# Four heads of the first tile side by side, the sums of the down matrix before its delta stage, and three turns by DMA

### What is the reference?

```python
q, k, v = (silu(causal_dwconv(h @ W, conv_w)) for W, conv_w in ...)   # 4 heads of 256
beta = sigmoid(h @ W_b)
delta_out = delta_rule_chunkwise(q, k, v, beta)      # chunks of 32, state S of 256x256 for each head
fir_s, fir_l = causal_dwconv(v, 3 taps), causal_dwconv(v, 31 taps)
hid = gelu(concat(h, fir_s, fir_l, delta_out) @ W_fuse1 + b_fuse1)
p = gates(hid @ W_fuse2 + b_fuse2)
x = x + rmsnorm(p0 * fir_s + p1 * fir_l + p2 * delta_out + p3 * v) @ W_o
# feed forward, x again normalized; w_gate, w_up (4096, 1024), w_down (1024, 4096)
weight_quant(w) = clip(round(w / s), -1, 1) * s,  s = mean(abs(w))    # over the whole matrix
act_quant(a) = round(a * 127 / rowmax) * rowmax / 127
z = silu(act_quant(y) @ wq_gate.T) * (act_quant(y) @ wq_up.T)
x = x + act_quant(z) @ wq_down.T
```

### What does the change do?

Three parts. (1) In the first tile the steps go over all four heads at once: two more sets of work buffers stand in memory that is free then, the PSUM banks are shared by two heads each. (2) All sums of the down matrix are made by VectorE, eleven of them before the first delta stage (two between the projections' copies), five inside it through one buffer; in the preparation six of ten diagonal matrices are built after the gate matrix has been scaled, not between its sums. (3) Input (tiles 1 to 7), delta output (tiles 1 to 7) and z of chunks 1 to 3 (all tiles) are turned by transposing DMAs from SyncE's queue into the operand's buffer, and the turns on TensorE and the copies after them go away. z of chunk t2 is written into the token buffer of chunk t2 - 1, so each chunk waits for the one before it. The functions `dve_h`, `dve_do`, `pe_h` and `pe_do` remain for the first tile.

```diff
@@ -92,13 +92,14 @@
 
     "const": (1, 16), "constg": (2, 16), "pre_pe": (1, 1), "pre_dve": (1, 1), "pre_act": (1, 1), "pre_dma": (1, 1),
     "cast": (2, 16), "wq_in": (8, 16), "wq_out": (4, 16), "wq_absA": (1, 1), "wq_mag": (1, 1), "wq_q": (1, 1),
-    "ds_in": (4, 16), "ds_v": (1, 1), "ds_a": (1, 1), "ds_sum": (1, 1), "ds_sc": (1, 1), "onesd": (1, 16),
+    "ds_in": (4, 16), "ds_v": (1, 1), "ds_sum": (1, 1), "ds_sc": (1, 1), "onesd": (1, 16),
     "dq_in": (4, 16), "dq_mag": (1, 1), "dq_q": (1, 1), "dq_out": (4, 16),
     "rtau_e": (1, 1), "nw_b": (1, 1), "wq_sum": (1, 1), "wq_sc1": (1, 1),
     "cdg": (1, 1), "dg_out": (2, 16), "wh_in": (2, 16), "dft_in": (1, 16),
 
     "ring": (NR, 16),
 
+    "h_in": (1, 16), "do_in": (1, 16), "z_in": (4, 16),
     "x_in": (1, 16), "x_res": (1, 16), "x_out": (2, 16), "ln_mv": (1, 1), "ln_p": (1, 1), "ln_r": (1, 1),
     "h_tok": (1, 1), "beta_a": (1, 1), "beta": (1, 1), "qcb": (1, 1), "vhead": (1, 1),
     "feat": (1, 1), "qsum": (1, 1), "ksum": (1, 1), "rn": (1, 1),
@@ -189,12 +190,14 @@
     prod = [[at(f"prod{k}_{i}", k0 + 4 * i, 2048) for i in range(2)] for k, k0 in enumerate((rb + 16, 16))]
     h_tok = at("h_tok", db + 16, 4096)
     DN = ("P0", "P1", "Pt0", "Pt1", "A", "B", "Yt", "c32", "c64", "loc")
-    dw = [{n: at(f"{n}_{sl}", db + 10 * sl + i, 512) for i, n in enumerate(DN)} for sl in range(2)]
-    for sl in range(2):
-        dw[sl]["u"] = at(f"u_{sl}", db + 10 * sl, 1024)
-        dw[sl]["w"] = at(f"w_{sl}", db + 10 * sl + 2, 1024)
+    DW = (db, db + 10, 72, 8)
+    dw = [{n: at(f"{n}_{sl}", 74 + i if sl == 3 and i > 7 else k0 + i, 512) for i, n in enumerate(DN)}
+          for sl, k0 in enumerate(DW)]
+    for sl, k0 in enumerate(DW):
+        dw[sl]["u"] = at(f"u_{sl}", k0, 1024)
+        dw[sl]["w"] = at(f"w_{sl}", k0 + 2, 1024)
         dw[sl]["Tn"], dw[sl]["Bb"], dw[sl]["Bk"] = dw[sl]["Yt"], dw[sl]["A"], dw[sl]["c64"]
-        dw[sl]["uadj"] = at(f"uadj_{sl}", db + 10 * sl + 7, 256)
+        dw[sl]["uadj"] = at(f"uadj_{sl}", k0 + 7, 256)
     tslc = at("tslc", db + 20, 4 * 512)
 
     wsl = [at(f"wsl{i}", 8 + 16 * i, 4096, F32) for i in range(8)]
...
@@ -438,7 +441,7 @@
             dve_h(e, w, 0, c)
         for wi in range(2):
             for n, u in enumerate(WORD[1::2]):
-                if wi == 0:
+                if wi == 0 and n < 2:
                     dve_dg(e, w, 2 * n)
                     dve_dg(e, w, 2 * n + 1)
                 w.wait_ge(*s["wq_in"].at(wi, u))
@@ -461,8 +464,8 @@
                 e.tensor_scalar(wt[:, :], wt[:, :], ffsc[:, 2 * wi:2 * wi + 1], MAGIC, ALU.mult, ALU.add
                                 ).then_inc(*s["wq_mag"].mark(g))
             if wi == 0:
-                dve_dg(e, w, 8)
-                dve_dg(e, w, 9)
+                for g in range(4, 10):
+                    dve_dg(e, w, g)
 
     def dve_dg(e, w, g):
         kind, n = DG[g]
@@ -481,8 +484,10 @@
         i.then_inc(*s["cdg"].mark(g))
 
     NH = 16
-    DS_ACT = {9: 6, 16: 8, 23: 10, 30: 12, 37: 14}
-    DS_DVE = {12: 7, 19: 9, 26: 11, 33: 13, 39: 15}
+    DS_DVE = {5: 11, 13: 12, 21: 13, 29: 14, 37: 15}
+
+    def ds_buf(h):
+        return h % 4 if h < 11 else 3
 
     def sp_d_sums(e, w):
 
@@ -491,24 +496,18 @@
         w.wait_ge(*s["ring"].at(4))
         for h in range(NH):
             if h >= 4:
-                w.wait_ge(*s["ds_a" if h - 4 in DS_ACT.values() else "ds_v"].at(h - 4))
-            e.dma_start(dsb[h % 4][:, :], slot(w_hbm["d"], h // 2, 2048, h % 2 * 2048)
-                        ).then_inc(*s["ds_in"].mark(h, slot=h % 4))
-        for h in range(NH - 4, NH):
-            w.wait_ge(*s["ds_a" if h in DS_ACT.values() else "ds_v"].at(h))
+                w.wait_ge(*s["ds_v"].at(h - 1 if h > 11 else h - 4))
+            e.dma_start(dsb[ds_buf(h)][:, :], slot(w_hbm["d"], h // 2, 2048, h % 2 * 2048)
+                        ).then_inc(*s["ds_in"].mark(h, slot=ds_buf(h)))
+        w.wait_ge(*s["dv"].at(0, "end"))
+        w.wait_ge(*s["da"].at(0, "end"))
 
     def dve_d_sum(e, w, h):
         w.wait_ge(*s["ds_in"].at(h))
-        e.reduce_sum(wqd[:, h:h + 1], dsb[h % 4][:, :], AXX, apply_absolute_value=True)
+        e.reduce_sum(wqd[:, h:h + 1], dsb[ds_buf(h)][:, :], AXX, apply_absolute_value=True)
         e.drain().then_inc(*s["ds_v"].mark(h))
 
-    def act_d_sum(e, w, h):
-        w.wait_ge(*s["ds_in"].at(h))
-        e.activation(dsb[h % 4][:, :], dsb[h % 4][:, :], AF.Abs, bias=0.0, scale=1.0, accum_out=wqd[:, h:h + 1])
-        e.drain().then_inc(*s["ds_a"].mark(h))
-
     def dve_d_total(e, w):
-        w.wait_ge(*s["ds_a"].at(14))
         e.reduce_sum(wqd[:, 16:17], wqd[:, 0:16], AXX).then_inc(*s["ds_sum"].mark())
 
     def pe_d_total(e, w):
@@ -766,8 +765,11 @@
 
     def pe_beta(e, w, t):
         h = hs[t % 2]
-        for c in range(NC):
-            emptied(w, h_bank(t, c), "h", t, c)
+        if t:
+            w.wait_ge(*s["h_in"].at(t, NC - 1))
+        else:
+            for c in range(NC):
+                emptied(w, h_bank(t, c), "h", t, c)
         bank_free(w, "X0")
         for c in range(NC):
             for k in range(8):
@@ -1046,6 +1048,8 @@
     NSTEP = 22
 
     def delta_steps(t):
+        if t == 0:
+            return [(t, rd, st, sl) for st in range(NSTEP) for rd in range(2) for sl in range(2)]
         return [(t, rd, st, sl) for rd in range(2) for st in range(NSTEP) for sl in range(2)]
 
     def pe_step(e, w, t, rd, st, sl):
...
@@ -1139,6 +1143,8 @@
                 i.then_inc(*s["full" + X].mark(*key))
             else:
                 need("dv", st - 1)
+                if t == 0:
+                    bank_free(w, X)
                 for half in range(2):
                     e.matmul(ps[X][:, 256:512], feat(q_feat, half, n), S_b[:, sp + half * 256:sp + half * 256 + 256],
                              start=(half == 0), stop=False)
...
@@ -1303,8 +1309,9 @@
             if 8 <= k < 24:
                 return ff[:, o * FW + (k // 16) * 512:o * FW + (k // 16) * 512 + 512]
             return (hs[it % 2] if k < 8 else do_feat)[:, o * 512:(o + 1) * 512]
-        for c in range(NC):
-            emptied(w, XY[c], "do", it, c)
+        if it == 0:
+            for c in range(NC):
+                emptied(w, XY[c], "do", it, c)
         for m in range(16):
             b = f"D{m % 4}"
             sl = ring_get(w, it, "f1", m)
@@ -1316,13 +1323,13 @@
                         w.wait_ge(*s["fs"].at(it, o))
                 if k == 16:
                     w.wait_ge(*s["fl"].at(it, NC - 1))
+                if k == 24 and it:
+                    w.wait_ge(*s["do_in"].at(it, NC - 1))
                 i = e.matmul(ps[b][:, :], chunk(sl, k), part(k),
                              start=(k == 0), stop=(k == 31))
             i.then_inc(*s["full" + b].mark("f1", it, m))
             if m:
                 pe_f2(e, w, it, m - 1)
-            if m >= 12 and it + 1 < NT:
-                pe_h(e, w, it + 1, m - 12)
         pe_f2(e, w, it, 15)
 
     def act_gelu(e, w, it, m):
@@ -1637,14 +1644,11 @@
         if front:
             dve_fl(e, w, it + 1, 0)
         dve_down(e, w, it, 0, 0)
-        dve_z_take(e, w, it, 1)
         dve_zrnd(e, w, it, 3, 0, 4)
         dve_down(e, w, it, 0, 1)
-        dve_z_take(e, w, it, 2)
         dve_down(e, w, it, 0, 2)
         if front:
             dve_fl(e, w, it + 1, 1)
-        dve_z_take(e, w, it, 3)
 
     def act_zq(e, w, it, t2, q0, q1):
         for q in range(q0, q1):
...
@@ -1677,10 +1678,6 @@
         for j in range(4):
             w.wait_ge(*s["zq"].at(it, t2 * 4 + j))
             turn(e, w, XY[j], [z_tok[t2][:, k * 128:(k + 1) * 128] for k in range(j * 8, j * 8 + 8)], "z", it, t2, j)
-
-    def act_z_take(e, w, it, t2):
-        for j in (0, 2):
-            act_z_take_one(e, w, it, t2, j)
 
     def act_z_take_one(e, w, it, t2, j):
         act_take(e, w, zfeat(it, t2)[:, j * 1024:(j + 1) * 1024], XY[j], 1, "z", it, t2, j)
@@ -1699,11 +1696,10 @@
             b = DOWN[0][t2]
             bank_free(w, b)
             for k in range(32):
-                if k % 8 == 0:
+                if k % 8 == 0 and t2 == 0:
                     emptied(w, XY[k // 8], "z", it, t2, k // 8)
-                if front and t2 == NC - 1 and k in (16, 24):
-                    pe_do(e, w, it + 1, k // 8 * 2 - 4)
-                    pe_do(e, w, it + 1, k // 8 * 2 - 3)
+                elif k % 8 == 0:
+                    w.wait_ge(*s["z_in"].at(it, t2, k // 8))
                 sl = ring_get(w, it, "d", k // 8)
                 i = e.matmul(ps[b][:, :], zfeat(it, t2)[:, k * 128:(k + 1) * 128],
                              sl[:, (k % 8) * 512:(k % 8) * 512 + 512], start=(k == 0), stop=(k == 31))
...
@@ -2064,6 +2052,33 @@
             w.wait_ge(*s["ring"].at(fl_free(t, 5)))
         e.dma_start(mats[:, :], dft_in).then_inc(*s["dft_in"].mark(t))
 
+    def sp_turn(e, w, sig, dst, src, t, c):
```

(51 more changed lines are left out.)

### What does the profiler show before the change?

How to read it: one execution, slowest core, us unless ns; L and a number is a source line. 1 busy time by engine, 2 the same in 40 slices (tenths; PEclk the granted TensorE clock), 3 DMA queues, 4 the chain that set the end, 5 groups by cost and what they waited for, 6 DMA issues and landing times.

```text
span 4067.4 us, 65051 instructions; the slowest of 8 cores (4049.1 to 4067.4 us)
## 1 busy us (share of the span) xinstructions
PE 3589.3 (88%) x21784; PEld 1838.9 (45%) x22007; DVE 1884.9 (46%) x3933; ACT 1702.4 (42%) x3108; POOL 370.3 (9%) x568
## 2 busy tenths in 40 slices
PE   1075889999999999999999999999999999999788
PEld 0033434554455445554455545554455545554344
DVE  5425417651466307651366307651366307651443
ACT  2555446441465217441464217441464317441222
POOL 0010002000110002000110002000110002000100
PEclk7587899999999999999999999999999999999899
DMA  8999786735321343115321343114321343114121
GB/s 242 245 244 143 241 227 127 148 84 189 131 81 53 119 166 125 53 53 188 139 84 48 119 171 125 52 54 179 138 93 48 113 176 122 52 58 176 63 69 67
DMA packets 96216, 508.82 MB, mean 125 GB/s; under 512 B 11801, under 2 KB 11963, under 8 KB 64410
## 3 DMA queue, kind: packets, MB, share of 16 engines
q0 software_dynamic: 66176, 363.70, 30.5%
q1 hardware_dynamic: 28570, 124.17, 8.9%
q10 hardware_dynamic: 1152, 16.78, 1.4%
HBM read 514.38 MB, written 59.51 MB: 141 GB/s over the span
## 4 chain that ended last, share of the span: by engine, by line
PE 62%; DVE 12%; DVEq 7%; issue 6%; DMA 5%; ACT 5%; ACTq 2%; SPq 0%; POOL 0%; another core or an unknown queue 0%; POOLq 0%
PE psD L1319 21%; PE psD L1534 11%; PE psD L816 7%; PE psD L1708 4%; PE psD L837 3%; PE psX L1726 3%; PE psY L1726 3%; DVE z L1582 3%; PE psX L244 1%; PE psY L244 1%; DMA s_wg<-qo 1%; PE psX L1295 1%; DVEq L1230 1%; DMA dqb<-w_d 1%; DVEq L1225 1%
## 5 line engine op out<-in xcount | busy, mean ns | idle before, releaser
L1534 PE MATMUL psD<-ringq,yqf 128*128 128x512 fp8e4 x4096 | 997.0, 381 | 33.4 <-ACT tslc L1560 21.5
L1534 PEld LDWEIGHTS psD<-ringq,yqf 128*128 128x128 bf16 x4096 | 383.0, 98 | 393.6 <-issue 66.5
L1319 PE MATMUL psD<-ff,ring 128*128 128x512 bf16 x2001 | 460.3, 380 | 2.1
L1331 ACT ACTIVATE hid<-psD,b1b 128x512 bf16<-128x512 f32 x128 | 87.9, 686 | 710.9 <-PE psD L1319 710.8
L816 PE MATMUL psD<-h,ring 128*128 128x512 bf16 x1505 | 363.7, 385 | 17.0 <-DMA ring<-w_v 5.9
L1319 PEld LDWEIGHTS psD<-ff,ring 128*128 128x128 bf16 x2048 | 200.7, 98 | 243.1 <-issue 2.5
L1582 DVE SCALAR_TENSOR_TENSOR z<-psD,ystat,tslc 128x512 bf16<-128x512 f32 x256 | 191.9, 750 | 159.8 <-PE psD L1534 110.5
L1560 ACT ACTIVATE tslc<-psD,ystat 128x512 bf16<-128x512 f32 x256 | 175.6, 686 | 195.8 <-PE psD L1534 171.7
L1319 PE MATMUL psD<-h,ring 128*128 128x512 bf16 x983 | 242.6, 384 | 3.5 <-DVE do_feat L262 1.4
L1319 PE MATMUL psD<-do_feat,ring 128*128 128x512 bf16 x1024 | 241.9, 379 | 0.4
L816 PEld LDWEIGHTS psD<-h,ring 128*128 128x128 bf16 x1536 | 149.5, 99 | 201.3 <-issue 32.1
(11 more groups left out here) (319 smaller groups left out, 5592.7 us busy)
## 6 DMA issues: line engine op xcount, KB each, us to landing
ring<-s_wf POOLq DMA_DIRECT2D x124, 1024.0 KB, 6.2
x<-x SPq DMA_DIRECT2D x16, 2048.0 KB, 11.2
ringq<-s_wg POOLq DMA_DIRECT2D x64, 512.0 KB, 3.6
ringq<-s_wu POOLq DMA_DIRECT2D x64, 512.0 KB, 3.5
ringq<-s_wd POOLq DMA_DIRECT2D x64, 512.0 KB, 4.1
ring<-s_cv POOLq DMA_DIRECT2D x48, 512.0 KB, 4.1
wsl<-w_g SPq DMA_DIRECT2D x8, 2048.0 KB, 32.7
s_wf<-w_f POOLq DMA_DIRECT2D x16, 1024.0 KB, 20.2
```

Of the source, the lines that this page charges most:

```text
L1319: i = e.matmul(ps[b][:, :], chunk(sl, k), part(k), start=(k == 0), stop=(k == 31))
L1331: e.activation(hid[:, (m % 2) * 512:(m % 2) * 512 + 512], ps[b][:, :], AF.Gelu, bias=b1b[:, m:m + 1], scale=1.0).then_inc(*s["free" + b].m ...
L1534: i = e.matmul(ps[b][:, :], yqf[it % 2][:, k * 512 + t2 * 128:k * 512 + t2 * 128 + 128], sl[:, k * 512:(k + 1) * 512], start=(k == 0), sto ...
```

### How long did it take before?

| | us |
|---|---|
| time, median of 3 runs | 4075.56 |
| range of the three | 4073.64 to 4144.12 |
| profiled execution, its own time | 4069.13 |
| its span on the slowest core | 4067.4 |
| TensorE busy | 3589.3 (88%) |
| VectorE busy | 1884.9 (46%) |
| ScalarE busy | 1702.4 (42%) |
| share of the final chain on TensorE | 62% |

### What did the forecast say?

TensorE was taken to set the pace in every tile but the first, where two chains wait on each other's latency. 4075 - 71 (turns) - 30 (first tile, net) + 21 (late z) = 3995 us, range 3925 to 4140 us.

### Faster or slower?

The edit saved 1.7% of the run time.

The changed kernel takes 4006.57 us (median of four runs: 4000.85, 4005.47, 4007.68 and 4336.61), against 4074.98 us before. The ratio is 0.9832, with a 95% interval of 0.9818 to 0.9845: 1.7% faster. The predicted time was 3995 us.

What follows compares the result with a forecast made beforehand.

Steps and rivals of the forecast that it cites:

- its four terms: Turns taken off TensorE -71 us, DMA giving back +21, four heads from 137 us to about 95, moved sums charged 12.
- the class within 2%: Whole kernel: time within 2% of before, chance 0.31; faster by over 2% had 0.46, slower by over 2% 0.23.
- TensorE sets the pace of the rounds, so turns taken off it shorten them: Every tile but the first: z's turns save 5.4 us in eight tiles, delta output and input 4.0 in seven; 71 us.
- The DMA gives 21 us of it back, because each chunk of z comes late: Down stage: chunks of z wait for one another, 0.9 us given back in three rounds of eight tiles, 21 us.
- Four heads abreast save 42 us of the first delta stage: First tile's delta stage: no engine is full, so four heads bring its 137 us to about 95.
- The moved sums cost 12 us: Before the first tile's delta stage: eleven sums come first and down matrix pieces land slowly; 12 us charged.
- The input arrives in good time, so its turns give nothing back: Gate stage: input is normalized with several chunks still to go, so its DMA turns are not tight; no cost charged.
- A slower kernel by turning DMAs at less than half the rate of plain ones: Down stage: a chunk takes 14 us, TensorE waits 168 us instead of 21, time 4142 us; no chance of its own.

### Why the time was forecast nearly right, and three of its four terms were not

The main cause of the measured 68 us is the turning of z, input and delta output by DMA. With those three turns alone on the kernel before, the time was 3993 to 4000 us, 78 us less; with the first tile's part alone (four heads at once and the moved sums) it was 4088 us, 13 us more (ratio 1.0031, interval 1.0017 to 1.0044). The forecast of 3995 us lies 12 us from 4006.57 by luck: the turns brought 28 us more than it had for them, and the first tile's part, forecast to save 30 us, cost 13. The 1.7% also fell into the class within 2%, which was given 0.31, and not into the one given most, 0.46 for over 2%.

- **TensorE sets the pace of the rounds, so turns taken off it shorten them: right.** A round of tiles 1 to 6 went from 458.9 to 447.6 us (medians of the cores). In the chain of the kernel before a turn of eight blocks took 0.45 us (0.55 us for the input), so 12 turns of z are 5.4 us, and those of delta output and input 4.0 us: 9.4 us. The rest goes with waiting that left with the turns: in the down stage of tile 1 TensorE stood for 2.2 us until ScalarE had copied z out of PSUM and for 0.7 us until VectorE had. With z alone put back on TensorE the round took 456.4 us, so z is worth 8.8 us, and the other two 2.5 us, less than the 4.0 of their turns; what took the rest of these is open.
- **The DMA gives 21 us of it back, because each chunk of z comes late: wrong.** I took a plain load of 1024 KB in 6.2 us and added issues and waits to it, so that each chunk of z would come 0.9 us late. Measured in the down stage of tile 1, four turning DMAs of a chunk are issued 1.23 us apart and land 2.9 us after their issue (median of all turns of z); the first eight blocks of 128x128 are all that a chunk's product needs to start, and twelve turns went out in 20.20 us beside 21 us of products. TensorE's only wait in the stage was 1.0 us for a weight. For z the term is zero, and with the copies' waits gone the turns brought 78 us where the forecast had 71 - 21 = 50. The Trainium skill, Advanced Engine Details and Errata, section X-Bar Transpose (TRN2), says that transposing DMAs are as fast as regular ones, and the trace does not speak against it: 256 KB every 1.23 us is 213 GB/s, and the plain ring loads brought 1024 KB in 6.6 us, 159 GB/s with their latency. The 350 to 400 GB/s that the same section expects were not seen in these series, which were issued 1.23 us apart.
- **Four heads abreast save 42 us of the first delta stage: wrong in size.** The step that failed was to read idle engines as room that more heads would fill. With the ten sums that stood inside the stage before, and their loads, left out of both, the stage took 118.5 us with four heads and 124.9 with two (medians of the cores, one run each): 6 us. TensorE was then busy for 79.6 of 118 us on core 0, so four heads fill no engine either. Why not (two heads on each PSUM bank, steps queued in order on every engine) was argued and not isolated.
- **The moved sums cost 12 us: wrong in size, and in place.** I charged the eleven sums ahead of the stage. From the first projection to the first delta step it was 94.1 us against 90.7 (medians of the cores; 97.3 against 90.1 on core 0), so these cost 3 us, and 5 came back from a preparation that ended earlier: the stage itself starts 2 us earlier than before. The loss comes from the five sums left inside: they go through one buffer, so each load can start only when the sum before is done, and VectorE stands in its queue until the piece has landed. The chain of the changed kernel has 40.17 and 20.75 us of such landings in a row, VectorE waited 19.2 and 13.9 us at a time, and the stage took 153.9 us against 140.3 before and 118.5 without the late sums. Taken together: the late sums cost four heads 35 us and cost two heads 15 (140.3 against 124.9), which is 20 us more, and four heads abreast save 6, so the stage is 14 us longer. The one buffer is argued from the order of loads and sums, as a run with more buffers is lacking. The pieces also came slowly while the DMA engines were full: from 336 to 400 us on core 0 the packets of GpSimd's queue (6.93 MB) took 84.3% of them and those of SyncE's (2.10 MB, two pieces) 11.7%. How much of the landing time this is was not separated. Against the forecast of -30 us the first tile's part costs +13.
- **The input arrives in good time, so its turns give nothing back: wrong in tile 1.** There its four turning DMAs stand in SyncE's queue behind 16 loads and 16 stores of the down matrix, and TensorE waited 16.7 us for them (11.2 to 18.6 us on the eight cores). This, and 6 us that the first tile's part alone adds to the round of tile 0 (483.3 us against 477.1), is why that round takes 477.1 us as before, although its down stage is 10 us shorter. With that input back on TensorE the round took 471.5 us, but the whole stayed at 3999 to 4006 us, since the DMA-bound start before it scattered by as much; what the wait is worth to the time stays open. In later tiles no such wait shows: it stands once in the trace of each core.
- **A slower kernel by turning DMAs at less than half the rate of plain ones,** so that a chunk takes 14 us, did not occur: the twelve turns of three chunks were issued within 20.20 us, and a turn landed 2.9 us after its issue (median). What the forecast did not have is what acted against the gain: sums that wait for their pieces in the queue of an engine that the delta rule needs.

### What carries over to other kernels?

Where TensorE sets the pace and the DMA share is low (0.16 in this down stage), turns of 2-byte operands can go to the DMA, as here: count TensorE's waits for the copies along with its turns, and let the product start on the first piece (the size of the pieces was not varied here). Before more independent work is offered to idle engines, look at what else is in their queues: one step that waits for a transfer holds up every chain whose steps stand behind it. And a DMA that TensorE needs must not stand behind a long stream of stores that wait on other engines in the same queue.

### What was not expected of the hardware?

- A transposing DMA of 128x1024 bf16 from SBUF to SBUF kept SyncE's queue for 1.23 us and landed 2.9 us after its issue (median; 2.8 to 5.8 us over all 96 of z). In these series of four the issues, 1.23 us apart, set the rate.
- It goes in very small packets: SyncE's queue has 189082 - 28570 = 160512 more of them for 164.04 - 124.17 = 39.87 MB, 248 bytes each. The DMA share of tile 1's down stage rises from 0.16 to 0.42, and the median of the ring's 1024 KB loads only from 6.2 to 6.6 us.
